# Slots completed on VectorE, x scattered with no sums between, and six shared blocks in the second route

### What is the reference?

```python
x = x + time_mix(layernorm(x))
x = x + ffn(layernorm(x))
x = x + retention(layernorm(x))
x = x + ffn(layernorm(x))

def ffn(x):                              # 4096 tokens, D=256, 64 experts, F=64, K=4
    logits = x @ router_w
    topk = top_k(logits + router_bias, 4)
    comb = normalised softmax scores of the four chosen experts
    routed = sum over chosen e of comb[e] * (silu(x @ wg[e]) * (x @ wu[e])) @ wd[e]
    shared = (silu(x @ swg) * (x @ swu)) @ swd      # two shared experts, 512 hidden units together
    return routed + shared
```

### Which lines change?

VectorE adds the last term itself and writes complete slots; POOL's sums, the waits for them and the array of last terms go. The second call of `experts` computes six blocks of the shared feed-forward in its route instead of seven, so the last stage computes two instead of one. In it VectorE multiplies after pairs 1 to 8 and adds the shared results after pairs 6, 9, 10 and 11.

```diff
@@ -922,13 +922,6 @@
             pool.iota(tile_no[0:NX // 2], [[P, 2]], base=0, channel_multiplier=2 * P,
                       allow_small_or_imprecise_dtypes=True).then_inc(sem("tables"), 1)
             powers = Chain(pool, sem("power_steps"))
-            columns = Chain(pool, sem("column_steps"))
-            AT_ONCE = BLK // 2
-
-            def add_last_term(n, t, i):
-                column = slot[:, t, i:i + 1]
-                last_term = first.rest[:, t - BLK:t - BLK + 1, i] if n < DONE else rest[:, t, i:i + 1]
-                columns.step(pool.tensor_tensor(column, column, last_term, ALU.add))
 
             def power(first, end):
                 pool.wait_ge(sem("var_ready"), end)
...
@@ -966,15 +959,7 @@
                         number_pairs().then_inc(sem("tables"), 1)
                         pool.wait_ge(sem("tables"), 2)
                     t = BLK * n + j
-                    if j % AT_ONCE == 0:
-                        add_last_term(n, t, 0)
                     for i in range(K):
-                        added = columns.n
-                        if i + 1 < K:
-                            add_last_term(n, t, i + 1)
-                        elif (j + 1) % AT_ONCE:
-                            add_last_term(n, t + 1, 0)
-                        pool.wait_ge(sem("column_steps"), added)
                         pool.indirect_dma_start(out=x_slots, in_=xn[:, t, :], in_offset=None,
                                                 out_offset=bass.IndirectOffsetOnAxis(ap=slot[:, t, i:i + 1], axis=0))\
                             .then_inc(sem(f"landed{n}"), 16)
...
@@ -1059,14 +1044,14 @@
                     steps.link(dve.tensor_tensor(picked[:, cells].rearrange("p (t i) e -> p t i e", i=K), by_choice[:, tiles],
                                                  place[:, tiles].unsqueeze(2).to_broadcast([P, count_of, K, E]), ALU.mult))
                     steps.link(dve.tensor_reduce(slot_f[:, cells], picked[:, cells], AX_X, ALU.add))
-                    here = slice(BLK * n + tiles.start, BLK * n + tiles.stop)
-                    row, rest_here = (of[:, here, :].rearrange("p t i -> p (t i)") for of in (slot, rest))
-                    steps.link(dve.tensor_copy(row, slot_f[:, cells]))
-                    steps.step(dve.tensor_scalar(within[:, cells], row, P - 1, None, ALU.bitwise_and))
-                    steps.link(dve.tensor_scalar(odd[:, cells], row, P.bit_length() - 1, 1, ALU.logical_shift_right,
+                    steps.link(dve.tensor_copy(row[:, cells], slot_f[:, cells]))
+                    steps.step(dve.tensor_scalar(within[:, cells], row[:, cells], P - 1, None, ALU.bitwise_and))
+                    steps.link(dve.tensor_scalar(odd[:, cells], row[:, cells], P.bit_length() - 1, 1, ALU.logical_shift_right,
                                                  ALU.bitwise_and))
-                    steps.link(dve.scalar_tensor_tensor(rest_here, odd[:, cells], float(1 - P), within[:, cells],
+                    steps.link(dve.scalar_tensor_tensor(within[:, cells], odd[:, cells], float(1 - P), within[:, cells],
                                                         ALU.mult, ALU.add))
+                    slots_here = slot[:, BLK * n + tiles.start:BLK * n + tiles.stop, :].rearrange("p t i -> p (t i)")
+                    steps.link(dve.tensor_tensor(slots_here, row[:, cells], within[:, cells], ALU.add))
                     dve.sem_inc(sem("slots_ready"), 1)
                 if n:
                     steps.link(dve.scalar_tensor_tensor(moved, fresh, 0.0, moved, ALU.is_gt, ALU.mult))
...
@@ -1574,15 +1559,15 @@
                 tiles = k.res[:, at:at + 2, :]
                 dve.tensor_tensor(tiles, tiles, down_ps[:, :, :], ALU.add).then_inc(sum_sem("down_read"), 1)
 
-            assert LATE == 1 and PAIRS == 2
+            assert FB == 6 and PAIRS == 2
             for pair in range(SUMMED):
                 add_choices(pair)
                 if 1 <= pair <= SH * LATE:
                     multiply(pair - 1)
                 if pair == 6:
                     add_down(0, 0)
-                if pair == 8:
-                    add_down(0, 1)
+                if 9 <= pair <= 11:
+                    add_down((pair - 8) // 2, (pair - 8) % 2)
 
         block = ctx.enter_context(nc.Block())
 
...
@@ -1831,14 +1815,9 @@
         steps.link(dve.tensor_copy(self.row, self.slot_f))
         steps.step(dve.tensor_scalar(self.within, self.row, P - 1, None, ALU.bitwise_and))
         steps.link(dve.tensor_scalar(self.odd, self.row, P.bit_length() - 1, 1, ALU.logical_shift_right, ALU.bitwise_and))
-        slots_here = self.k.slot[:, BLK * n:BLK * (n + 1), :].rearrange("p t i -> p (t i)")
-        if n < self.SENT:
-            steps.link(dve.scalar_tensor_tensor(self.within, self.odd, float(1 - P), self.within, ALU.mult, ALU.add))
-            steps.link(dve.tensor_tensor(slots_here, self.row, self.within, ALU.add))
-        else:
-            steps.step(dve.tensor_copy(slots_here, self.row))
-            steps.link(dve.scalar_tensor_tensor(self.rest.rearrange("p t i -> p (t i)"), self.odd, float(1 - P), self.within,
-                                                ALU.mult, ALU.add))
+        steps.link(dve.scalar_tensor_tensor(self.within, self.odd, float(1 - P), self.within, ALU.mult, ALU.add))
+        steps.link(dve.tensor_tensor(self.k.slot[:, BLK * n:BLK * (n + 1), :].rearrange("p t i -> p (t i)"), self.row,
+                                     self.within, ALU.add))
         dve.sem_inc(self.sem("first_slots"), 1)
         if n:
             steps.link(dve.scalar_tensor_tensor(self.moved, self.fresh, 0.0, self.moved, ALU.is_gt, ALU.mult))
...
@@ -2807,7 +2786,7 @@
         time_mix(nc, k, x, w_rvk, w_out, time_decay, time_first)
         experts(nc, k, "moe1", 1, False, 6, 0, router_w, router_bias, w_gu, w_d, sw_gu, sw_d)
         first = retention(nc, k, w_qk, w_vg, w_o, b_q, b_k, b_vg, b_o, gn_w, gn_b, gamma, sw_gu, sw_d, router_w, router_bias, x.shape[0])
-        experts(nc, k, "moe2", 2, True, 7, k.res.shape[1], router_w, router_bias, w_gu, w_d, sw_gu, sw_d, out=out, first=first)
+        experts(nc, k, "moe2", 2, True, 6, k.res.shape[1], router_w, router_bias, w_gu, w_d, sw_gu, sw_d, out=out, first=first)
 
 
 def kernel(**inputs):
```

More of the change, by code:

```diff
@@ L590, in experts @@
     slot_f = arena.take(BLK * K)
+    row = arena.take(BLK * K).bitcast(I32)
     within = arena.take(BLK * K).bitcast(I32)
@@ L608, in experts @@
     sht = arena.take(HRING, N)
-    rest = arena.take(NT, K).bitcast(I32)
     assert arena.at <= (first.TOP if first else k.ZERO_AT - 8 * k.LEAD)
@@ L653, in experts @@
     WD_LOADS = NB + 2
-    assert NB - AHEAD < FB <= NB
+    assert 1 <= FB < NB - AHEAD + 2
     with ExitStack() as ctx:
@@ L1640, in __init__ @@
         here = arena.at
-        arena.at = arena.floats - (NB + 8) * E - 208
+        arena.at = arena.floats - (NB + 8) * E - 192
         self.TOP = arena.at
@@ L1652, in __init__ @@
         self.offset = arena.take(self.SEEN, BLK)
-        self.rest = arena.take(BLK, K).bitcast(I32)
         arena.at = 0
```

### What did one profiled run look like?

One profiled execution on the slowest core, in us unless ns is written; L12 is line 12 of the kernel. 1 busy time (PEld: TensorE's weight loads), 2 busy tenths in 40 slices (PEclk: granted clock), 3 DMA queues, 4 the chain that ended last, 5 costly groups with the idle time before them and its releaser, 6 DMA issues. The chain is left out here.

```text
span 1513.6 us, 24640 instructions
## 1 busy us (share of the span) xinstructions
PE 1254.9 (83%) x7408; PEld 864.8 (57%) x7408; DVE 1105.6 (73%) x2756; ACT 687.5 (45%) x1464; POOL 989.8 (65%) x1308
## 2 busy tenths in 40 slices
PE   6688576998499998899898998778999788888861
PEld 3344353665488886556465665655665666666621
DVE  5899978768166665448586877868675499899868
ACT  6999521221166665243514253232220477766710
POOL 4999758888655553776666634367888277777720
PEclk9899757999699999899999999979999999999976
DMA  9910072232778786621212110164232766664278
GB/s 355 414 57 0 0 306 100 93 108 97 200 255 273 268 281 218 211 72 47 70 29 71 35 40 8 44 244 169 101 104 101 195 197 199 205 200 154 63 290 307
DMA packets 109398, 233.83 MB, mean 154 GB/s; under 512 B 21544, under 2 KB 43471, under 8 KB 108757
## 3 DMA queue, kind: packets, MB, share of 16 engines
q1 hardware_dynamic: 81076, 164.03, 32.2%
q0 software_dynamic: 27648, 68.23, 13.2%
q10 hardware_dynamic: 544, 0.00, 0.0%
HBM read 125.44 MB, written 115.11 MB: 159 GB/s over the span
## 5 line engine op out<-in xcount | busy, mean ns | idle before, releaser
L978 POOL DMA_INDIRECT slots_x<-arena,slot x240 | 251.1, 1046 | 43.0 <-POOL slot L931 33.6
L1340 POOL DMA_INDIRECT pairs_y<-arena x192 | 188.4, 981 | 84.8 <-issue 44.8
L762 PE MATMUL moe_wide<-arena 128*128 128x512 f32 x416 | 198.2, 623 | 17.8 <-DVE arena L1091 17.8
L1259 PE MATMUL moe_narrow<-arena 128*128 128x128 f32 x1536 | 206.5, 279 | 0.4 <-POOL arena L1201 0.4
L1259 PEld LDWEIGHTS moe_narrow<-arena 128*128 128x128 f32 x1536 | 189.6, 195 | 2.2 <-issue 1.0
L1403 DVE TENSOR_TENSOR arena<-arena,moe_narrow 64x128 f32<-64x128 f32 x384 | 111.5, 290 | 102.8 <-ACT arena L1307 87.1
L484 POOL DMA_INDIRECT arena<-slots_y,slot x128 | 131.1, 1024 | 83.5 <-DMA arena<-slots_y,slot 51.7
L1272 PE MATMUL moe_wide<-arena 64*128 64x256 f32 x768 | 122.2, 416 | 39.8 <-DVE arena L1403 38.9
L1301 ACT ACTIVATE arena<-moe_narrow 128x512 f32<-128x512 f32 x192 | 114.6, 597 | 75.8 <-PE moe_narrow L1248 72.8
L1248 PE MATMUL moe_narrow<-ident,arena 128*128 128x128 f32 x768 | 126.0, 288 | 21.1 <-DMA arena<-slots_x 21.1
L762 PEld LDWEIGHTS moe_wide<-arena 128*128 128x128 f32 x416 | 81.5, 201 | 103.7 <-issue 100.8
(11 more groups left out here) (342 smaller groups left out, 2464.7 us busy)
## 6 DMA issues: line engine op xcount, KB each, us to landing
arena<-slots_x SPq DMA_DIRECT2D x192, 264.0 KB, 3.4
slots_x<-arena SPq DMA_DIRECT2D x48, 528.0 KB, 15.7
slots_y<-arena SPq DMA_DIRECT2D x96, 256.0 KB, 3.3
arena<-w_gu SPq DMA_DIRECT2D x2, 8192.0 KB, 29.0
arena<-pairs_y SPq DMA_DIRECT2D x32, 512.0 KB, 4.7
residual<-x SPq DMA_DIRECT2D x8, 512.0 KB, 8.8
arena<-sw_gu SPq DMA_DIRECT2D x4, 1024.0 KB, 5.8
slots_x<-arena,slot POOLq DMA_INDIRECT x256, 2.5
```

What stands on the lines that cost most here:

```text
L762: last = pe.matmul(bank[:, :], sgu[:, h, at:at + P], xnt[n % TRING][:, h, :], start=h == 0, stop=h == KH - 1)
L978: pool.indirect_dma_start(out=x_slots, in_=xn[:, t, :], in_offset=None, out_offset=bass.IndirectOffsetOnAxis(ap=slot[:, t, i:i + 1], axis=0))\
L1259: last = pe.matmul(h_ps[n % 2][:, j * P:(j + 1) * P], weights[:, n % 3, j, h, :], xt[:, n % XTRING, (j * KH + h) * P:(j * KH + h + 1) * P] ...
L1340: pool.indirect_dma_start(out=slots.y_of, in_=ytile[:, n % YRING, j, :], in_offset=None, bounds_check=slots.pairs - 1, oob_is_err=False, o ...
```

### How fast was the old version?

| what | value |
|---|---|
| median of three runs | 1518.98 us |
| profiled execution: time, span | 1515.35 us, 1513.6 us |
| granted TensorE clock, mean | 0.927 |
| PE, DVE, POOL, ACT busy | 1254.9, 1105.6, 989.8, 687.5 us |
| POOL scatters of x in the routes (L978), 240 | 251.1 us busy, 43.0 us idle before them |
| POOL slot sums (L931), 240 | median 0.196 us |
| windows 350-380, 380-400 (end of route 1): PE busy | 23.93 of 30, 8.98 of 20 us |
| windows 1120-1150, 1150-1180 (end of route 2): PE busy | 30.00 of 30, 25.59 of 30 us |
| window 1460-1480 (last stage): DVE busy | 20.00 of 20 us |

### What did the forecast say?

Each route was taken to end with its last engine (POOL in route 1, shared feed-forward in route 2), the last stage bound by VectorE. Sum: -9.6 - 14.1 + 5.6 = -18.1 us from 1519, so 1501 us, range 1492 to 1511.

### Did it help?

The edit saved 1.0% of the run time.

| | before | changed |
|---|---|---|
| median, runs of one comparison | 1515.6 us (1509.6 to 1519.89, 10 runs) | 1500.71 us (1495.88 to 1503.69, 10 runs) |
| ratio, 95% interval | | 0.990 [0.9881, 0.9919] |
| profiled execution: time, span | 1515.35, 1513.6 us | 1500.02, 1498.3 us |
| POOL busy; idle before its scatters of x | 989.8; 43.0 us | 928.2; 115.6 us |

The account below looks back on a forecast made before the run.

Parts of the forecast that it names:

- each route ends with its last arrival: Meeting of all engines ending each route: POOL last in route 1 (402.0 us), TensorE and VectorE in route 2 (1187.5).
- 18.1 us: Whole kernel: predicted total gain, -9.6 - 14.1 + 5.6, taken from 1519 us.
- over 1%: Whole kernel: outcome of being faster by over 1%, given 0.66.
- within 1%: Whole kernel: outcome of a time within 1% of before, given 0.30.
- Without the sums POOL catches up and waits for slots: Both routes: POOL at 1.28 us a scatter outpaces TensorE's 24 us block, ending about 21.5 us after the last slots.
- the very term: Route 1: ends at 392.4 us instead of 402.0, 9.6 us saved.
- the landing: End of route 2: about 1.5 of 15.6 us saved go to the last scatter's landing, hidden before; route 1 charged none.
- The pace: POOL's scatters without sums: 0.98 plus 0.30 us of issue, 1.28 us each.
- Route 2: Six shared blocks make POOL last, 1171.9 us instead of 1187.5: 15.6 us saved, 14.1 in the sum.
- The last stage: Moved block costs VectorE 4.1 us of multiplies and additions plus perhaps 1.5 waiting for down projections: 5.6 us.
- The rival, scatters that choke back to back: POOL stays at 1.5 us, route 1 gains nothing, route 2 11 us, VectorE stalls 6: about 1518 us; slower given 0.04.

Follow-up runs that it names:

- the repeated comparison: The changed kernel run again, unchanged, as a control against the kernel before: 1500.55 us median against 1516.33, ratio 0.989.

### Why was the prediction right?

The prediction gave 1501 us; the median was 1500.71 us. The main cause is the one it named: each route ends with its last arrival, and the change moved both. With the shared block moved alone the kernel took 1508.75 us (1516.44 before in that comparison) and route 2 ended 11.9 us sooner; with the new scatters alone it took 1508.43 us, route 2 stayed within 0.2 us, and only route 1 gained; with both, route 1 is 7.6 us and route 2 13.1 us shorter, and the last stage gives 5.4 us back: 15.3 us.

That the forecast is met to 0.3 us is in part luck. It took 18.1 us from 1519 us, the median of three runs; the median of ten was 1515.6, and the gain 15 us. A starting time 3.4 us too high and a gain 3 us too large cancel. The measured gain is 1.0%, with an interval from 0.8 to 1.2%: it lies on the line between "over 1%", to which the prediction gave 0.66, and "within 1%", to which it gave 0.30, and does not decide between them.

- "Without the sums POOL catches up and waits for slots" held. Before, the last block's first scatter in route 1 began 9.6 us after its slots were ready; after, POOL waits for the slots, and its last scatter ends 21.3 us after them (predicted 21.5). From the product that precedes the slots to the last scatter's start it was 33.3 us before and 23.7 after, 9.6 us less, the very term.
- Of that 9.6 only 7.6 reached the end of route 1. The mis-sized step is the landing: the prediction took it as the same before and after in route 1. The last scatter is now issued while the late loads of w_d, the experts' second weights, still fill the DMA engines, so the next stage's first load comes 3.9 us after its start instead of 2.5. With those loads held back the last five scatters, at the same spacing, landed in 2.4 to 2.5 us and that first load came 1.0 us earlier; the remaining 0.4 us stays open. A later arrival of the slots, by 0.7 us from the start of the route, is the rest; its cause is not known either.
- The pace: removing a sum of 0.20 us and its 0.16 us gap brings back a gap of 0.30 us between two scatters, so a scatter takes 1.27 us instead of 1.37. That 0.1 us is worth little within one block; it counts as it adds up over blocks. Before, POOL needed 23.8 us for a block, as long as the next slots took to come, so the 9 us that it had fallen behind in the first blocks, whose slots came 17 us apart, stayed to the end. With sums in the last four blocks only, the kernel took 1502.18 us, POOL was 2.1 us behind at the last block, and route 1 took 1.4 us longer than with none.
- Route 2: predicted 14.1 us, measured 13.1. TensorE and VectorE were last by 12.9 us before; with six blocks VectorE ends just before POOL. With six blocks and the sums kept the route took 178.5 us, with no sums 177.3: the sums are worth 1.2 us there, the moved block the rest. The missing 1.0 us is the landing again: the prediction allowed 1.5 us after the last scatter's end, and it was 2.5; with the loads of w_d held back it was 1.5.
- The last stage: predicted 5.6 us, measured 5.4, from other parts, and that agreement is luck. Six operations that follow each other at 0.60 us (3.6 us, not 4.1) and 3.1 us of waiting for the down projections (not 1.5) make 6.7; the last store then landed 1.2 us sooner after VectorE's end. Those waits were 1.4 to 4.4 us in the traces with two late blocks, so this term is uncertain by 3 us.
- The rival, scatters that choke back to back, did not happen: the spacing stayed 1.27 us with landings of up to 8.4 us. Its 1.5 us a scatter is the mean over a whole block before (23.8 us for 16); in the last block it was already 1.37.

The prediction's sum was 18.1 us. In the traces 2.0 us of it are missing in route 1 and 1.0 in route 2, and the last stage gave back 0.2 less: 15.3 us. The medians give 14.9 and, in the repeated comparison, 15.8, which is within what the other stages vary between executions.

### What carries over to other kernels?

Where a stage ends at a meeting of engines, ask of each end which engine came last and by how much: work moved away from that one pays only up to the next arrival. Here moving a shared block let VectorE end route 2 16.9 us sooner, and the route 11.9. An instruction between two equal ones can fill an issue gap that is there anyway, so taking it out is worth less than it lasts, here 0.10 of 0.36 us. A consumer that falls behind early and then just keeps pace carries the backlog to the end of the stage: look for where it was made, and for whether any later block leaves room to repay it.

### What did the runs show of the hardware?

- Of a scatter of x the profile mostly shows 0.96 us on POOL, and the data lands 2.4 us after the start on quiet DMA engines, and up to 8.4 us beside the loads of w_d in a route's last block. The Trainium skill, "Perfetto Trace Analysis", section "DMA Instruction — SWDGE (GPSIMD)", says that the instruction's interval ends when the descriptors have been generated and not when the data has moved; the trace agrees. The Trainium skill's "DMA: Bandwidth & Descriptors", section "Queues, rings and completion order", says that each DMA engine takes turns between its queues packet by packet; the landings of up to 8.4 us beside the w_d loads, and a median of 2.5 without, go with that, though no run here shows the turns themselves.
- A scatter that starts while VectorE works on one of its 1.2 us products with a bf16 input of 1,024 elements lasts until 0.8 us after the product's end: 1.74 us where it started 0.31 us into the product, 1.01 where it started 1.03 us into it. The one that had begun before the product took its usual 0.96 us:

```profile
319.66 1.23 DVE L1044 TENSOR_TENSOR arena<-arena 128x1024 f32<-128x1024 bf16 x1
319.97 1.74 POOL L963 DMA_INDIRECT slots_x<-arena,slot  x1 [0.30 <-issue]
320.92 1.22 DVE L1046 TENSOR_REDUCE arena<-arena 128x16 f32<-128x1024 f32 x1
...
325.13 0.96 POOL L963 DMA_INDIRECT slots_x<-arena,slot  x1 [0.31 <-issue]
325.37 1.22 DVE L1065 TENSOR_TENSOR arena<-arena 128x1024 f32<-128x1024 bf16 x1
326.40 1.01 POOL L963 DMA_INDIRECT slots_x<-arena,slot  x1 [0.30 <-issue]
```

  In the kernel before, scatters that start 0.16 us into the reduction take the 0.98 us that they take elsewhere there, so it is the product that goes with the stretch. The traces show the coincidence in time; why it is so, no run here shows.
- The same sixteen products of the third down projection took 3.69, 5.38 or 6.63 us, by the granted clock of their stretch (columns: stretch, its length, busy time of PE, PEld, DVE, ACT, POOL, then the clock). The first line is of the kernel with sums in blocks 4 to 7 only, the second of the kernel before with six shared blocks in route 2:

```profile
1475.12:1478.81 3.69, 3.69 (x16) 2.92 (x16) 3.02 (x8) 0.00 (x0) 0.00 (x0) 1.00 0.76 285
```

```profile
1475.32:1481.95 6.63, 6.63 (x16) 5.04 (x16) 3.02 (x8) 0.00 (x0) 0.00 (x0) 0.55 0.87 281
```

At a clock of 1.00 (2.4 GHz throughout) VectorE's waits are 1.4 us, at 0.55 (near the 1.2 GHz level) 4.4 us. TensorE had idled 3.17 us before the first and 4.99 us before the second, but the idle time alone does not order the durations: after 3.39 us of it (the kernel with the w_d loads held back) the products took 6.41 us at a clock of 0.57, and after 7.53 us (the kernel before) 5.46 us at 0.68.
